# Cross attention and a mixture of experts: eight gather buffers for four, clears ahead of the first scatter, one-column context sums

**Profiler page.** One profiled execution on the slowest core, in us unless ns is written; L12 is line 12 of the kernel. 1 busy time (PEld: TensorE's weight loads), 2 busy tenths in 40 slices (PEclk: granted clock), 3 DMA queues, 4 the chain that ended last, 5 costly groups with the idle time before them and its releaser, 6 DMA issues.

```text
span 110.9 us, 2701 instructions
## 1 busy us (share of the span) xinstructions
PE 102.0 (92%) x882; PEld 89.9 (81%) x882; DVE 92.2 (83%) x304; ACT 60.6 (55%) x165; POOL 63.5 (57%) x78
## 2 busy tenths in 40 slices
PE   6949998996979999999999999999999999999870
PEld 2427837972347999999999999999999999989760
DVE  5699995668999789999999999899999999779380
ACT  0529536488424866666666666666666666540811
POOL 7872200344018777877777777877877777730000
PEclk9999999999999999999999999999999999999998
DMA  2999999960500121111111221121113331110834
GB/s 71 275 363 420 416 420 418 417 268 5 201 6 25 53 50 52 31 49 52 49 49 55 49 47 50 56 46 38 39 49 53 53 49 47 47 55 29 269 129 142
DMA packets 6992, 13.84 MB, mean 125 GB/s; under 512 B 1137, under 2 KB 4338, under 8 KB 6978
## 3 DMA queue, kind: packets, MB, share of 16 engines
q1 hardware_dynamic: 4016, 9.50, 22.6%
q0 software_dynamic: 1440, 3.04, 11.0%
q10 hardware_dynamic: 1522, 1.12, 3.3%
HBM read 11.08 MB, written 2.59 MB: 123 GB/s over the span
## 4 chain that ended last, share of the span: by engine, by line
PE 64%; DVE 13%; DMA 11%; issue 4%; POOL 3%; ACT 2%; SPq 0%; ACTq 0%; POOLq 0%; DVEq 0%
PE ps L995 17%; PE ps L999 17%; PE ps L1012 15%; DMA cc<-results_dram 5%; DMA results_dram<-y,dst_i 4%; PE ps L921 4%; DMA xs<-x 3%; PE ps L982 2%; PE ps L974 2%; PE ps L870 2%; POOL results_dram L364 2%; PE ps L935 2%; PE ps L967 1%; DVE stats L565 1%; POOL rstd L333 1%
## 5 line engine op out<-in xcount | busy, mean ns | idle before, releaser
L472 ACT ACTIVATE act<-ps,ws 128x128 f32<-128x128 f32 x92 | 33.8, 368 | 23.1 <-PE ps L995 19.6
L819 DVE SCALAR_TENSOR_TENSOR hT<-ps,ws,act 128x128 f32<-128x128 f32 x92 | 31.7, 350 | 6.3 <-ACT act L472 0.9
L995 PE MATMUL ps<-xT,ws 128*128 128x128 f32 x184 | 35.7, 276 | 0.2 <-ACT xT L453 0.2
L999 PE MATMUL ps<-xT,ws 128*128 128x128 f32 x184 | 35.6, 275 | 0.0
L359 POOL DMA_INDIRECT xg<-tokens_dram,src_i x22 | 24.9, 1132 | 12.7 <-DVE src_i L748 6.3
L995 PEld LDWEIGHTS ps<-xT,ws 128*128 128x128 f32 x184 | 27.9, 192 | 0.7 <-issue 0.6
L364 POOL DMA_INDIRECT results_dram<-y,dst_i x21 | 24.7, 1175 | 6.4 <-issue 4.6
L999 PEld LDWEIGHTS ps<-xT,ws 128*128 128x128 f32 x184 | 27.9, 192 | 0.0
L1012 PE MATMUL ps<-ws,hT 128*128 128x128 f32 x184 | 24.4, 276 | 0.2 <-DVE y L778 0.2
L754 DVE COPY ws<-w_all 128x1672 f32 x22 | 22.7, 1037 | 0.0
L1012 PEld LDWEIGHTS ps<-ws,hT 128*128 128x128 f32 x184 | 22.4, 192 | 0.3 <-DVE y L778 0.3
(11 more groups left out here) (159 smaller groups left out, 109.3 us busy)
## 6 DMA issues: line engine op xcount, KB each, us to landing
w_all<-wpack SPq DMA_DIRECT2D x8, 836.0 KB, 13.2
tokens_dram<-xn SPq DMA_DIRECT2D x2, 272.0 KB, 2.2
cc<-ctxn SPq DMA_DIRECT2D x2, 256.0 KB, 5.4
cc<-ctxT SPq DMA_DIRECT2D x1, 512.0 KB, 6.3
cc<-results_dram SPq DMA_DIRECT2D x2, 256.0 KB, 4.6
cc<-results_dram ACTq DMA_DIRECT2D x2, 256.0 KB, 4.9
xg<-tokens_dram,src_i POOLq DMA_INDIRECT x22, 3.1
results_dram<-y,dst_i POOLq DMA_INDIRECT x21, 2.6
```

Of the source, the lines that this page charges most:

```text
L472: sc.activation(act[:, t % 2, c, :], gate_of(FC * t + c), ACT.Gelu, bias=ws[:, t % SLOTS, 2 * F + c:2 * F + c + 1]).then_inc(act_done, 1)
L819: v.scalar_tensor_tensor(out=hT[:, t % 2, c, :], in0=up_of(FC * t + c), scalar=ws[:, t % SLOTS, 2 * F + FC + c:2 * F + FC + c + 1], in1=ac ...
L995: pe.matmul(gate_of(k), ws[:, w, c * P:(c + 1) * P], xT[:, q, :], start=True, stop=True).then_inc(gate_ps, 1)
L999: pe.matmul(up_of(k), ws[:, w, F + c * P:F + (c + 1) * P], xT[:, q, :], start=True, stop=True).then_inc(up_ps, 1)
```

**Starting point.**

| what | value |
|---|---|
| time, median of 3 runs (lowest to highest) | 112.9 us (112.37 to 112.98) |
| the profiled execution's own time, its span | 112.71 us, 110.9 us |
| TensorE matmul busy, share of the span | 102.0 us, 92% |
| VectorE busy | 92.2 us, 83% |
| ScalarE busy | 60.6 us, 55% |
| GpSimd busy | 63.5 us, 57% |
| gathers (L359) | 22, 24.9 us busy, mean 1132 ns; 3.1 us from issue to landing (median) |
| scatters (L364) | 21, 24.7 us busy, mean 1175 ns; 2.6 us from issue to landing (median) |
| weight copies on VectorE (L754) | 22, 22.7 us busy, mean 1037 ns |
| granted TensorE clock, mean of the span | 0.996 |

**Reference program.**

```
xn = layernorm(x)
for m in (global, local):            # channel attention, 4 heads of 32 channels
    q, k, v = xn * wq + bq, ctx * wk + bk, ctx * wv + bv
    scores = einsum('bhdn,bhen->bhde', q, k) * 128 ** -0.5
    att   += einsum('bhde,bhen->bhdn', softmax(scores), v)
x = x + 2 * att * wp + bp
t = layernorm(x)
probs = softmax(t @ router_w.T); the 2 largest of 8 experts for each token
x = x + sum over the chosen e of probs[e] *
        ((gelu(t @ wg[e].T + bg[e]) * (t @ w1[e].T + b1[e])) @ w2[e].T + b2[e])
```

**Patch.** The gather buffers (`XG`) go from four to eight, so eight gathers are issued before the loop, and inside the loop tile t + 8 is gathered at step t. The two clears move from the steps after the last gather to step 2, just before the first scatter. The copy of the context into heads of 33 columns, the 33rd all ones, is left out: TensorE multiplies the context as it lies, and makes the sums by a product of its own with one column of ones. Two small scalings of factors move from VectorE to ScalarE.

```diff
-XG = 4
+XG = 8
@@
-        c33 = sb("c33", [P, B, H, HD + 1])
@@ GpSimd
-            pool.memset(c33[:, :, :, HD], 1.0).then_inc(ones_col, 1)
@@
             for t in range(1, SENT + 2):
                 if t + XG < T:
                     gather(t + XG)
-                elif t + XG < T + LATE:
-                    clear(t + XG - T)
                 if t == 2:
                     pool.wait_ge(dst_done, 1)
+                    for j in range(LATE):
+                        clear(j)
                 if t >= 2:
                     scatter(t - 2)
@@ ScalarE
+                if g == 0:
+                    sc.wait_ge(small_in, 16)
+                    sc.mul(bq_sum[:], col[:, 2:4], float(P)).then_inc(factors, 1)
                 context_sums(g)
+            sc.mul(wp2[:], col[:, 4:5], 2.0).then_inc(factors, 1)
@@ VectorE
             for g in range(GN):
-                gs = slice(g * GB, (g + 1) * GB)
-                v.wait_ge(c_in[g], 16)
-                v.tensor_copy(c33[:, gs, :, 0:HD], cn[:, gs, :].rearrange("p b (h j) -> p b h j", h=H)).then_inc(c33_done, 1)
                 normed(g)
@@
-            v.tensor_scalar(bq_sum[:], col[:, 2:4], float(P), None, ALU.mult).then_inc(factors, 1)
-            v.tensor_scalar(wp2[:], col[:, 4:5], 2.0, None, ALU.mult).then_inc(factors, 1)
-            v.wait_ge(factors, 2)
+            v.wait_ge(factors, 1)
@@
+            v.wait_ge(factors, 2)
             for g in range(GN):
                 after(last[g])
                 v.scalar_tensor_tensor(out=flat(s, g), in0=flat(s, g), scalar=wp2[:], in1=over(rsum, g),
@@ TensorE
-                pe.wait_ge(c33_done, g + 1)
                 for b in range(GB):
                     n = g * GB + b
                     pe.wait_ge((xn_dve, xn_act)[n % 2], n // 2 + 1)
                     for h in range(H):
                         hs = slice(h * HD, (h + 1) * HD)
-                        mm = pe.matmul(G[g][hs, b, :], xn[:, n, hs], c33[:, n, h, :], start=True, stop=True)
+                        pe.matmul(G[g][hs, b, 0:HD], xn[:, n, hs], cn[:, n, hs], start=True, stop=True)
+                        mm = pe.matmul(G[g][hs, b, HD:HD + 1], xn[:, n, hs], ones[:, 0:1], start=True, stop=True)
                     mm.then_inc(g_ps, 1)
```

More of the change, by code:

```diff
@@ L224, in program @@
         xn_dve = sem("xn_dve"); xn_act = sem("xn_act")
-        g_ps = sem("g_ps"); qsum_done = sem("qsum_done"); bias_done = sem("bias_done"); c33_done = sem("c33_done")
+        g_ps = sem("g_ps"); qsum_done = sem("qsum_done"); bias_done = sem("bias_done");
         s_done = sem("s_done"); exp_done = sem("exp_done"); attn_done = sem("attn_done")
@@ L873, in _ @@
             warm(14, 6)
-            pe.wait_ge(ones_col, 2)
+            pe.wait_ge(ones_col, 1)
             def ctx_sums(g):
```

**After the run.** Slower: a run takes 2.7% more time than it did.

| | time, us | ratio to before, 95% interval |
|---|---|---|
| before (4 runs) | 112.69 (112.37 to 112.98) | |
| changed (4 runs) | 115.81 (115.42 to 116.13) | 1.0274 (1.0231 to 1.0317) |

The change made the kernel slower by 3.1 us. The profiled execution took 116.03 us, with a span of 114.2 us.

The account below looks back on a forecast made before the run. TensorE was taken to bound the kernel from the routing on, at 2.79 us a tile. Sum: 112.9 - 0.3 (front) + 1.9 (stall) + 0.4 (GpSimd's slower stretches) - 0.8 (end) = 114.1 us, range 111.9 to 116.2.

Parts of the forecast that it names:

- The front: Before the first gather: two VectorE copies and two small VectorE operations removed, GpSimd's power less disturbed; 0.3 us gained.
- Where the first scatter goes: GpSimd's queue: twelve indirect DMAs ahead instead of six, so the first scatter moves from 42.34 to 51.28 us.
- The stall: Fifth result, due at 52.30 us, waits for the first scatter's landing at some 54.2 us; about 1.9 us reach TensorE.
- GpSimd's slower stretches: In the tiles until the gathers end: GpSimd doesn't catch up, so slower stretches, harmless before, cost perhaps 0.4 us.
- The end: After the gathers: GpSimd has only scatters left, the last starts and lands sooner; at most 1.0 us back, 0.8 taken.
- The forecast's other side: GpSimd reaches the first scatter at about 49.5 us, almost no stall, 111.9 us; chance of over 0.5% faster 0.24.

**Why the prediction was wrong.**

**The main cause.** The kernel became slower because VectorE's fifth result had to wait until the first scatter had landed. With the changed order twelve indirect DMAs stand ahead of that scatter on GpSimd, and there were four result buffers. In the trace VectorE stood idle for 2.06 us until that scatter had landed. With eight result buffers and nothing else altered the kernel took 111.5 us in place of 115.8 us (ratio to before 0.989, upper bound 0.998, in place of 1.027); with only the two clears moved back it took 111.55 us (0.995, upper bound 0.9995). Neither is slower than before.

**The front (forecast 0.3 us gained).** Right in kind: the first gather started 0.5 us earlier, at 32.29 us for 32.78 us. GpSimd's second power (for the reciprocal square root of the variance), which was expected to be less disturbed without VectorE's copy, took 1.01 us, and 1.22 us before.

**Where the first scatter goes (forecast 51.28 us, the place of the thirteenth DMA before).** Right: it started at 51.03 us. The old sequence of GpSimd's DMAs could be counted off, as they ran back to back with 0.30 us between them; they began 0.5 us sooner than before and took 0.2 us longer. On why some take longer beside VectorE's weight copies, the Trainium skill, page "SBUF — State Buffer", section "SBUF: two separate sides", says that a VectorE operation in a two-port mode holds the port pair it shares with GpSimd exclusively, and that GpSimd can't write its descriptors meanwhile. The trace of before agrees that the two get in each other's way: a scatter that started at 51.28 us, just ahead of the weight copy of 51.36 to 52.38 us, took 1.21 us, while those clear of a copy took 0.97 to 0.99 us. No run here shows that the port is the reason.

**The stall (forecast 1.9 us).** This is the step that failed, in size; the mechanism was right. The forecast let the fifth result, due at 52.30 us, wait until the first scatter had landed at some 54.2 us. Both ends were off. The scatter landed at 55.36 us, 4.33 us after its start, where the forecast had 2.9 us; the same scatter took 3.7 us in two other traces of this order and 4.3 us in a third. The forecast had taken about the median, though the trace of before has a scatter in the loop that took 3.6 us (started at 45.33 us) and its last took 4.0 us. And the front had brought the undelayed fifth result forward, to 51.98 us in the kernel with the clears moved back, which the forecast left out here. The result came at 55.46 us, so against an undelayed one the wait is worth 3.5 us and not 1.9. VectorE's idle time in the trace is shorter, 2.06 us, because the low clock near 34 us had already put the fifth result back (to 53.36 us in the trace with eight result buffers). Spans at full clock lay 4.1 to 4.5 us above those with eight result buffers; there is no trace of these, so the last 0.6 us or more stay open. What made this landing slow wasn't found. Clears right ahead of the scatter are not enough: with four gather buffers and early clears it landed 2.7 us after its start. GpSimd's instruction itself was short (0.97 us), and the Trainium skill, page "Perfetto Trace Analysis", section "DMA Instruction — SWDGE (GPSIMD)", warns of just that: such an instruction ends in the profile when its descriptors are written, not when the data has moved. Here the two lay 3.4 us apart.

**The clock (not in the forecast).** In the two profiled executions TensorE, after its pause of 2.0 us, got a clock of 0.5 for over 3 us. The result of tile 7 comes 1.9 us further behind than that of tile 4 (5.1 against 3.2 us). With the pause filled by products the clock stayed at 1.0 there and only 0.5 us were added between these two results; the whole kernel was still 1 us slower than the changed one beside it (115.81 for 114.86 us), in its trace for slow output stores and otherwise for a cause that wasn't found. That the pause brings the fall fits these three traces and is not shown, as the filled pause was traced once and the fall isn't in every execution. The changed kernel has executions with a mean clock of 1.0, and their spans are 2.1 us or more above those before at full clock. So this comes on top of the main cause and isn't it.

**GpSimd's slower stretches (forecast 0.4 us).** Nothing: from tile 8 to tile 19 the results took 30.70 us, before 30.68 us. Once the stall had pushed VectorE back, no later result waited.

**The end (forecast 0.8 us given back, because GpSimd has only scatters left).** From the last result on, the end got 1.6 us shorter, but not for that reason alone, if at all. With the context sums changed alone, and gathers and clears as before, it took 8.2 us from the last result as well, and that kernel ran 111.6 us in all, 1.3% under before. There the read went out 2.4 us after the last scatter's start, before 4.0 us; it was 2.4 to 2.9 us in every trace but that of before, also where the clears stood late. So the gain is that of a last scatter that landed sooner, and why is open. In executions at full clock eight result buffers with the new order gave 109.0 us and the sums alone 109.1 to 109.2 us, so the new order of gathers and clears was worth 0.2 us at most even without its stall.

**The forecast's other side** was that GpSimd reaches the scatter near 49.5 us, so that little stall is left and the time is 111.9 us (112.9 less its two gains of 0.3 and 0.8 us is 111.8). It did not happen with the clears early; it is nearly what happens with them late, where the scatter starts at 48.01 us.

The sum, with what was measured in the two traces: 110.9 - 0.5 (front) + 1.4 (low clock near 34 us, from 110.4 - 109.0 us with eight result buffers) + 2.1 (wait for the scatter, which would be 3.5 without the former) + 1.9 (behind the pause, most of it the low clock) - 1.6 (end) = 114.2 us. At full clock the spans give it more simply: some 110.8 us before, 1.8 us less with eight result buffers (109.0 us, where the forecast's two gains were 1.1 us), and 4.1 to 4.5 us more for the wait (where the forecast had 1.9 + 0.4 = 2.3 us), which makes 113.1 to 113.5 us. So the gains were set too low and the stall by more. About 0.8 us of the 3.1 us measured is in neither, as it lay outside the spans.

**What to carry to other kernels.**

When one engine issues several kinds of DMA in order, anything put ahead of the first write-back delays it by whole instructions, so deeper buffers for reading can need more for writing too (here eight result buffers removed the wait; no number between four and eight was tried). Count the instructions ahead, and compare the landing, not the issue, with when the buffer is wanted again. Take the landing from the slow end of what the trace has (3.6 and 4.0 us here, at a median of 2.6 us), as a wait is ended by the one that is late. A stall of the engine that feeds TensorE can cost more than its length; look at the granted clock and the number of matmuls behind it, since the busy share says nothing.

**What was not expected of the hardware.**

- A pause of TensorE of 2.0 us was followed by over 3 us at a granted clock of 0.5, in both traces of the changed kernel. That it is the cause is not shown. A fall near 34 us came in some executions and not in others of one and the same kernel; it cost 1.4 us where nothing hid it (spans of 110.4 and 109.0 us with eight result buffers).
- The same scatter, at the same place of the order, landed 3.7 us after its start in two traces and 4.3 us in two; those in the loop of the kernel before took 2.2 to 3.6 us, the median being 2.6 us.
- A delay of TensorE ahead of a wait for a DMA can be free: of the changed kernel, executions with a mean clock of 0.985 (112.6 to 113.4 us) were no longer than those with 1.0 (113.1 and 113.5 us), though the lower mean cost 1.4 us with eight result buffers.
